# Query and key projections of four experts, each 128-wide weight block as two strips of 64 output channels

## The edit

In `project_k` and `project_q` each product of a 128-column weight block is written as two products of 64 weight columns, the first into partitions 0 to 63 of the output, the second into partitions 64 to 127. The moving tile, the sum over the two input chunks, the output places, the waits and the signals stay as they are.

```diff
--- before.py
+++ after.py
@@ -803,9 +803,10 @@
                 if e == 3:
                     pe.wait_ge(scores_in, e)
                 for k in range(C):
-                    last = nc.tensor.matmul(k_place(e)[:, T * c:T * (c + 1)],
-                                            weight(f"e{e}_qkv", k, 3 * D, slice(D + P * c, D + P * (c + 1))), xt[:, k],
-                                            start=k == 0, stop=k == C - 1)
+                    for q in (0, P // 2):
+                        last = nc.tensor.matmul(k_place(e)[q:q + P // 2, T * c:T * (c + 1)],
+                                                weight(f"e{e}_qkv", k, 3 * D, slice(D + P * c + q, D + P * c + q + P // 2)), xt[:, k],
+                                                start=k == 0, stop=k == C - 1)
                 if c == C - 1:
                     last.then_inc(ek_full, 1)
 
@@ -817,9 +818,10 @@
                 if e == 3:
                     pe.wait_ge(scores_in, e)
                 for k in range(C):
-                    last = nc.tensor.matmul(q_place(e)[:, T * c:T * (c + 1)],
-                                            weight(f"e{e}_qkv", k, 3 * D, slice(P * c, P * (c + 1))), xt[:, k],
-                                            start=k == 0, stop=k == C - 1)
+                    for q in (0, P // 2):
+                        last = nc.tensor.matmul(q_place(e)[q:q + P // 2, T * c:T * (c + 1)],
+                                                weight(f"e{e}_qkv", k, 3 * D, slice(P * c + q, P * c + q + P // 2)), xt[:, k],
+                                                start=k == 0, stop=k == C - 1)
                 if c == C - 1:
                     last.then_inc(eq_full, 1)
```

## What the kernel has to compute

```python
def _encoder_layer(x, iw, ib, ow, ob, l1w, l1b, l2w, l2b, n1w, n1b, n2w, n2b):
    b, s, d = x.shape
    hd = d // H
    qkv = x @ iw.T + ib
    q, k, v = jnp.split(qkv, 3, axis=-1)
    rs = lambda t: t.reshape(b, s, H, hd).transpose(0, 2, 1, 3)
    q, k, v = (rs(q), rs(k), rs(v))
    scale = jnp.asarray(hd, x.dtype) ** 0.5
    scores = jnp.einsum('bhqd,bhkd->bhqk', q, k) / scale
    attn = jax.nn.softmax(scores, axis=-1)
    o = jnp.einsum('bhqk,bhkd->bhqd', attn, v).transpose(0, 2, 1, 3).reshape(b, s, d)
    o = o @ ow.T + ob
    x = _layernorm(x + o, n1w, n1b)
    ff = jax.nn.relu(x @ l1w.T + l1b) @ l2w.T + l2b
    return _layernorm(x + ff, n2w, n2b)
...
expert_outs = jax.vmap(_encoder_layer, ...)(x, in_proj_w, ...)
return jnp.einsum('be,ebsd->bsd', gate_weights * mask, expert_outs)
```

## Where the time went without the edit

| | |
|---|---|
| time, median of 3 runs | 130.5 us (129.9 to 131.94) |
| the profiled execution's own time | 131.53 us |
| its span, slowest core (core 5) | 128.9 us (all cores 126.0 to 128.9) |
| mean granted TensorE clock, cores | 0.981 to 1.000 |
| TensorE matmul busy | 117.1 us, 91% of the span |
| TensorE weight loads busy | 102.1 us, 79% |
| VectorE, ScalarE, GpSimd busy | 69.4, 40.7, 30.3 us |
| chain that ended last | TensorE 73%, VectorE 14%, issue 7%, GpSimd 3% |

### One profiled run, no edit

One profiled execution on the slowest core, in us unless ns is written; L12 is line 12 of the kernel. 1 busy time (PEld: TensorE's weight loads), 2 busy tenths in 40 slices (PEclk: granted clock), 3 DMA queues, 4 the chain that ended last, 5 costly groups with the idle time before them and its releaser, 6 DMA issues.

```text
span 128.9 us, 3188 instructions; the slowest of 8 cores (126.0 to 128.9 us)
## 1 busy us (share of the span) xinstructions
PE 117.1 (91%) x1245; PEld 102.1 (79%) x1245; DVE 69.4 (54%) x186; ACT 40.7 (32%) x116; POOL 30.3 (24%) x48
## 2 busy tenths in 40 slices
PE   6998888999999999798598999979999999999970
PEld 6995556899899997677567788758989899988960
DVE  0005463500656878389408578888757768551422
ACT  3015352243122060100101223654426446524310
POOL 8503100100171000107005500070180117225201
PEclk9999999999999999999869999999999999999998
DMA  3999999999999999999999751891001100000000
GB/s 81 255 279 312 319 335 344 325 342 354 327 352 348 322 253 217 229 325 419 310 306 295 290 191 38 295 370 50 10 5 34 37 5 0 0 0 5 0 0 23
DMA packets 7439, 25.79 MB, mean 200 GB/s; under 512 B 1349, under 2 KB 2457, under 8 KB 6145
## 3 DMA queue, kind: packets, MB, share of 16 engines
q1 hardware_dynamic: 7136, 25.33, 61.4%
q10 hardware_dynamic: 290, 0.28, 0.7%
HBM read 24.86 MB, written 0.07 MB: 193 GB/s over the span
## 4 chain that ended last, share of the span: by engine, by line
PE 73%; DVE 14%; issue 7%; POOL 3%; ACT 1%; POOLq 0%; DVEq 0%; ACTq 0%
PE f_bank L559 9%; PE f_bank L931 8%; PE f_bank L956 7%; PE f_bank L707 4%; PE a_bank L546 4%; POOL rstd L470 3%; PE a_bank L727 3%; PE a_bank L668 3%; PE a_bank L907 3%; DVE h L1339 2%; PE s_bank L727 2%; PE f_bank L546 2%; PE a_bank L790 2%; PE s_bank L859 2%; PE a_bank L587 2%
## 5 line engine op out<-in xcount | busy, mean ns | idle before, releaser
L470 POOL TENSOR_TENSOR rstd<-var_eps,minus_half 72x1 f32<-72x1 f32 x14 | 8.4, 604 | 80.4 <-DVE var_eps L1232 73.7
L931 PE MATMUL f_bank<-x,w 128*128 128x72 f32 x128 | 21.5, 260 | 0.2 <-ACT x L1163 0.2
L559 PE MATMUL f_bank<-zeros 128*128 128x128 f32 x132 | 19.4, 304 | 1.1 <-DVE zeros L1267 1.1
L559 PEld LDWEIGHTS f_bank<-zeros 128*128 128x128 f32 x132 | 18.4, 216 | 2.5 <-DVE zeros L1267 1.1
L931 PEld LDWEIGHTS f_bank<-x,w 128*128 128x128 f32 x128 | 19.0, 191 | 1.4 <-issue 0.8
L956 PE MATMUL f_bank<-w,hid 128*72 128x128 f32 x96 | 17.6, 274 | 0.0
L1175 ACT ACTIVATE hid<-f_bank,bias 128x72 f32<-128x72 f32 x32 | 10.2, 319 | 14.8 <-PE f_bank L931 14.5
L1230 DVE BATCH_NORM_STATS2 stats<-a_bank 72x6 f32<-72x256 f32 x4 | 1.7, 428 | 17.9 <-PE a_bank L668 7.3
L956 PEld LDWEIGHTS f_bank<-w,hid 128*72 128x72 f32 x96 | 10.1, 145 | 0.0
L1069 ACT ACTIVATE z<-centred,rstd 72x128 f32<-72x128 f32 x5 | 2.0, 401 | 15.7 <-POOL rstd L470 15.7
L1270 DVE BATCH_NORM_STATS2 stats<-a_bank 72x6 f32<-72x256 f32 x1 | 0.4, 428 | 9.8 <-PE a_bank L599 9.8
(11 more groups left out here) (215 smaller groups left out, 231.2 us busy)
## 6 DMA issues: line engine op xcount, KB each, us to landing
w<-in_weights SPq DMA_DIRECT2D x10, 1024.0 KB, 21.5
w<-in_weights SPq DMA_DIRECT2D x6, 768.0 KB, 21.8
w<-in_weights SPq DMA_DIRECT2D x9, 512.0 KB, 16.9
w<-in_weights SPq DMA_DIRECT2D x11, 256.0 KB, 16.1
w<-in_residuals SPq DMA_DIRECT2D x5, 288.0 KB
w<-w SPq DMA_DIRECT2D x18, 36.0 KB
scratch<-in_patches ACTq DMA_DIRECT2D x1, 216.0 KB, 4.0
kc<-in_constants SPq DMA_DIRECT2D x1, 208.0 KB, 8.8
```

What stands on the lines that cost most here:

```text
L470: nc.gpsimd.tensor_tensor(rstd[:, n:n + 1], var_eps[:, n:n + 1], minus_half[:], ALU.pow).then_inc(rstd_ready, 1)
L559: nc.tensor.matmul(o[:, 0:P], zeros[:], zeros[:], start=True, stop=True)
L931: product = nc.tensor.matmul(up_place(j), weight(f"e{e}_up", k, FF, slice(P * j, P * (j + 1))), x1[:, k], start=k == 0, stop=k == C - 1)
```

## Expected

TensorE was taken to bound the kernel from the last layer's first norm on. An out-projection 0.9 to 1.1 us earlier plus 0.7 at expert 3, less a little, gave 1.5 us: 129.0 us, range 127.9 to 130.1.

## On the chip

New time over old: 0.9882, so faster.

| | before | after |
|---|---|---|
| time, median | 130.63 us (22 runs, on the chips of the comparison) | 129.94 us (22 runs) |
| ratio of the undisturbed runs | 1 | 0.9882, 95% interval 0.985 to 0.9913 |
| time of the profiled execution | 131.53 us | 129.1 us |
| span of its slowest core | 128.9 us | 126.6 us |

The account below looks back on a forecast made before the run.

Parts of the forecast that it names:

- Price of a strip, 34 ns: First layer's strip-form expert up-projections: 48 instructions in 1.65 us, 34 ns each, so sixteen, for four blocks, would take 0.55 us.
- Less a little for entering and leaving short strip runs.: At the ends of short strip runs in the K and Q projections: a small unsized deduction, bringing 1.6 to 1.8 to 1.5 us.
- should give back about 0.7 us: Expert 3's K and Q, 0.92 and 1.04 us in a stretch without idle, should together save about 0.7 us.
- "0.9 to 1.1 us" ahead of expert 0's norm: Expert 0's out-projection starts 0.9 to 1.1 us earlier; experts 0 to 2 save about 1.9, but it waits for VectorE.
- The rest lengthens the idle before 85.20.: Before expert 0's norm: savings of experts 0, 1 and 2 beyond the out-projection's earlier start only lengthen TensorE's idle before 85.20 us.
- The sum.: Whole kernel: earlier out-projection plus expert 3's saving, 1.6 to 1.8 us, less a little for short strip runs: 1.5 us.
- The way to slower, that short runs do not overlap,: K and Q projections: each strip costs a full-width 0.11 us, about 64 more, 136 us or so; slower by over 2% 0.04.

## Looking back

### Why the prediction was right in its time and wrong in its reasons

K(e) and Q(e) are the K and Q projection of expert e. The main cause of the gain: two strips of 64 output channels sit in different column halves of the array and run side by side. Four weight blocks take 16 strip instructions in 0.50 us (31 ns each) where eight full-width ones take 0.89 us (112 ns each). With both strips of each block put into the same half, and nothing else changed but that each strip was its own group, a projection took 1.14 us, or 1.00 directly behind another, and the kernel became 2% slower than before (ratio 1.0205, 1.0131 to 1.028). This is what the Trainium skill states on the page "TensorEngine Tiling (Array Packing)", section Key Properties: different tiles can run weight loads and matmuls in parallel. The trace agrees, with the numbers above.

What the change gives net of its costs was measured as 1.53 us from the first K projection to the normed tokens of expert 1, and as a ratio of 0.9882 (0.985 to 0.9913) over the whole kernel. The forecast was 1.5 us, 129.0 us with a range of 127.9 to 130.1; 129.94 us was measured, against 130.63 us before.

Step by step:

- **Price of a strip, 34 ns, read from the strip-form up-projections of an earlier layer.** Right: 31 to 34 ns in the new place.
- **"Less a little for entering and leaving short strip runs."** This is the term that was mis-sized. The prediction counted about 0.33 us a projection, 2.6 us in all, and saw no large cost at the borders. At the pace of a long run eight projections at 0.39 us each (0.89 - 0.50) would even give 3.1 us, 2.9 of them ahead of the point where they count; 1.5 us arrived. Seven runs of strips share the missing 1.4, 0.2 us each on the average. They do not share it evenly. K(0) and Q(0), which start after an idle and run together, save 2.00 - 1.22 = 0.78 us, and the product behind them takes 0.14 more. K(1), alone between other products, saves 0.19 and the product behind it takes back 0.14: 0.05 us of 0.39 is left.

  Not all of the 1.4 need be border, for ScalarE now stands close by in two places: ahead of the first half of Q(2) TensorE is idle for ScalarE's queries, 0.19 us where it was 0.12, and the out-projection's first load starts at 79.22 us, just behind ScalarE's last write of the output (79.21), so cheaper borders would have gained nothing there. With half of each projection in strips and half at full width, two round trips in each, a projection took 1.30 us against 0.92 at full width: 0.30 us a round trip, and the kernel took 1.0215 of the time before (1.0038 to 1.0393), though half of its products were the cheap form.

  The weight loads show where it goes. Around K(3), kernel before (start us, us, engine, line):

```profile
92.57 0.08 PEld L965 LDWEIGHTS a_bank<-kc,gw 72*4 72x4 f32 x1
92.64 0.97 PEld L806 LDWEIGHTS s_bank<-xt,w 128*128 128x128 f32 x8
93.53 0.30 PEld L931 LDWEIGHTS f_bank<-x,w 128*128 128x128 f32 x2
```

  and the changed kernel:

```profile
90.61 0.08 PEld L967 LDWEIGHTS a_bank<-kc,gw 72*4 72x4 f32 x1
90.79 0.57 PEld L807 LDWEIGHTS s_bank<-xt,w 128*64 128x64 f32 x16
91.44 0.30 PEld L933 LDWEIGHTS f_bank<-x,w 128*128 128x128 f32 x2
```

  Before, the first load of K(3) starts 0.07 us behind the load ahead of it, after the change 0.18 us. Before, the next product's load starts (93.53) while the last load of K(3) still runs (to 93.61); after, it starts 0.08 us after the last strip's load has ended (91.36). The strips' own loads shrink from 0.97 to 0.57 us, but from the load before to the load behind only 0.96 becomes 0.83. The same page and section of the Trainium skill say that changing the tiling mode drains TensorE; these pauses agree with it.
- **Expert 3's K and Q "should give back about 0.7 us".** They gave 0.38 us: two separate runs, each with its borders (0.2 us each; two projections at 0.39 would be 0.78). With expert 3 put back to full width the stretch returned from 4.84 to 5.23 us, and the 1.14 us ahead of it stayed. With K(3) moved next to Q(3), so that one pair of borders fell away, the stretch became 0.11 us shorter, not 0.2: TensorE then came too early to the next up-projection, which waited for ScalarE (0.23 us from load to load instead of 0.07).
- **"0.9 to 1.1 us" ahead of expert 0's norm, because the out-projection waits for VectorE.** The size was nearly right (1.14 us), the reason wrong. VectorE's run did start 0.64 us earlier, as the prediction said, but nothing waited for its end: the normalised output is ready 0.3 us before TensorE takes it up (77.96 and 78.26 us). With strips for experts 1 and 2 alone, VectorE's run started no earlier than before, yet the stretch from K(0) to the transposition of expert 0's normed tokens shortened by 0.5 us, to 14.55. What was missing had been spent on TensorE, most of it at the borders. The prediction had read a busy VectorE as a bound without asking when TensorE takes up its result; the trace before already showed 0.4 us of slack there (79.73 and 80.15 us).
- **"The rest lengthens the idle before 85.20."** Wrong, since there was no rest. The transposition of expert 0's normed tokens, before and after, with the idle ahead of it in brackets:

```profile
85.20 0.32 PE L553 MATMUL a_bank<-kc,z 72*128 72x72 f32 x2 [0.81 <-DVE z L1449]
```

```profile
83.24 0.32 PE L553 MATMUL a_bank<-kc,z 72*128 72x72 f32 x2 [0.81 <-DVE z L1451]
```

  0.81 us both times. The last half of K(2), which runs behind the out-projection, could not show there: the product behind it, the transposition of the probabilities, waits for ScalarE (done at 80.77 us, TensorE goes on at 80.84).
- **The sum.** 1.6 to 1.8 less a little gave 1.5, and 1.53 was measured. It held by luck: the 0.8 to 1.0 us that it took off ahead of expert 0's norm (1.9 down to 0.9 to 1.1) for a wait on VectorE that did not exist stood where the price of the borders belonged, and the 0.3 us too much at expert 3 was made up by the "little" and by what it had too low ahead of the norm.
- **The way to slower, that short runs do not overlap,** did not happen: where four strips stood between full-width products, with half of each projection in strips, their matmuls still started in pairs 7 ns apart. (The sum behind it was off too: 64 more instructions at 0.11 us are 7.0 us, so 137.5 and not 136 us.) That they must lie in different halves was shown, that they must alternate was not: with the order lower, lower, upper, upper the kernel still had a ratio of 0.9906 (0.9866 to 0.9947).

### What to carry to other kernels

When the moving tile is short (72 columns here) and a strip takes clearly less time than a full-width product even in a single half (62.5 against 112 ns here), two 64-wide strips in different column halves nearly halve the time of a block, 0.22 to 0.125 us. Count the runs, not only the blocks: a round trip from full width to strips and back cost 0.2 us on the average and 0.3 between full-width products, against 0.1 us saved a block, so in this kernel a run must hold more than two to three blocks to gain (one of four gained 0.05 us), and neighbouring strip work should stand together, provided nothing else then waits. And before an engine off the chain is called the limit, look at when its result is ready and when it is asked for.

### What the runs showed of the hardware

- The two halves keep their own pace: once under way each takes a strip every 62.5 ns, alone or beside the other.
- Strips need not alternate in the program to run side by side: with four instructions for one half followed by four for the other, 14 of 16 matmuls of a projection started in pairs 6 to 14 ns apart, 16 strip instructions of a second projection still took 0.50 us, and a lone projection 0.70 instead of 0.65 us.
- In a single half 16 strips took 1.00 us, 62.5 ns each, with the same 72 moving columns as a full-width product at 112 ns. So the moving columns alone do not set the full-width pace; that the 128-column weight load does is likely, but not tested by changing it.
- A profile can put the price of a border on the innocent neighbour: the chain shows the strips at 0.65 us and the product behind them 0.15 us longer than it was.
